# Column jobs of one to three blocks, longer zero runs and split blank copies in a graph layer with experts

## What was changed

`plan_columns` counts in blocks, no longer in pairs of blocks: a job covers two row tiles (windows 2a and 2a+1) by one to three blocks, and may reach up to the row just done, odd or even. Its model has other constants. The zero fill reads runs of 896 numbers in place of 224. The blank copies are 33 in place of 17, each half as large, and go out from chunk 5 in place of chunk 17. The first four w1 loads move to ScalarE's queue; a step's b2 has a semaphore of its own, for which only VectorE waits; gamma and beta are loaded behind the rows, into the room of `tot_all`.

```diff
+ZEROS = 7 * P
-MM = 0.436
+WIDE = 3
+BLOCK_US = 0.434
-POOL_T0 = 28.0
-LANDING = 12.0
-LATE = 24.0
+POOL_T0 = 38.0
+LANDING = 12.2
+ROWS_T0 = 177.0
+FULL = 26
...
-    free = 178.0
-    level = [a for a in range(PAIRS)]
+    def ready(w):
+        return POOL_T0 + POOL_US * (chunk_at(w + 1) if w + 1 < W else COLS) + LANDING
+
+    free = ROWS_T0
+    level = [2 * a for a in range(PAIRS)]
     after = []
     for w in range(W):
-        ready = POOL_T0 + POOL_US * chunk_at(w + 1) + LANDING
-        free = max(free, ready) + (W + w) * MM
+        free = max(free, ready(w)) + (W + w) * BLOCK_US
         jobs = []
-        until = POOL_T0 + POOL_US * (chunk_at(w + 2) if w + 2 < W else COLS) + LANDING + LATE
-        whole = (w + 1) // 2
-        while w + 1 < W:
-            b = min((level[a] for a in range(whole)), default=whole)
-            a = next((a for a in range(whole) if level[a] == b and b < whole), None)
-            if a is None or free + 4 * MM > until:
+        until = ready(w + 1) + (3.0 if w < FULL else 24.0) if w + 1 < W else 0.0
+        pairs = [a for a in range(PAIRS) if 2 * a + 1 <= w]
+        while pairs:
+            a = min(pairs, key=lambda a: (level[a], a))
+            n = min(WIDE, w + 1 - level[a])
+            if n <= 0 or (n < WIDE and w >= FULL):
                 break
-            jobs.append((a, b))
-            level[a] += 1
-            free += 4 * MM
+            took = 2 * n * BLOCK_US
+            if free + took > until:
+                break
+            jobs.append((a, level[a], level[a] + n))
+            level[a] += n
+            free += took
         after.append(jobs)
...
-def column_blocks(a, b):
+def column_blocks(a, s0, s1):
-    return [(v, [s for s in (2 * b, 2 * b + 1) if v <= s]) for v in windows_of(a)]
+    return [(v, range(max(s0, v), s1)) for v in windows_of(a)]
...
         def fill_window(eng, w):
             wait(eng, zeroed[w % ZS], 16 * (w // ZS))
-            eng.dma_start(adj_w[w, :, 0:W * P].rearrange("p (a b) -> p a b", b=224),
-                          over(zeros[:, :], 0, [[0, W * P // 224], [1, 224]])).then_inc(zeroed[w % ZS], 16)
+            eng.dma_start(adj_w[w, :, 0:W * P].rearrange("p (a b) -> p a b", b=ZEROS),
+                          over(zeros[:, :], 0, [[0, W * P // ZEROS], [1, ZEROS]])).then_inc(zeroed[w % ZS], 16)
-        def blank_slots(eng, e):
-            first, tiles = (e * CAP, CAP // P) if e < X else (X * CAP, SPARE)
+        def blank_slots(eng, k):
+            e, half = k // 2, CAP // P // 2
+            first, tiles = (e * CAP + (k % 2) * half * P, half) if e < X else (X * CAP, SPARE)
...
-                    if c - LEAD - 1 >= 12 and c - LEAD - 13 <= X:
+                    if c - LEAD - 1 < BLANKS:
                         act.wait_ge(blank_out, 48)
-                        blank_slots(act, c - LEAD - 13)
+                        blank_slots(act, c - LEAD - 1)
...
-            for s in range(4):
-                load_w1(s, expert_of(s))
...
-                sp.dma_start(b2_r[x8], b2[bass.ds(e, 1), :].partition_broadcast(P)).then_inc(xs_in[x8], 16)
+                sp.dma_start(b2_r[x8], b2[bass.ds(e, 1), :].partition_broadcast(P)).then_inc(b2_in[x8], 16)
...
             act.wait_ge(steps_ready, 1)
+            for s in range(4):
+                load_w1(act, s, expert_of(act, s))
...
-            def sum_column(q, a, b):
+            def sum_column(q, a, s0, s1):
                 slot = next_slot()
                 wait(pe, col_kept, q - CB + 1)
-                pe.wait_ge(y_kept, 2 * b + 2)
+                pe.wait_ge(y_kept, s1)
...
             def turn_xs(s):
-                pe.wait_ge(xs_in[s % XR], 32 * (s // XR + 1))
+                pe.wait_ge(xs_in[s % XR], 16 * (s // XR + 1))
```

More of the change, by code:

```diff
@@ L122 @@
 W2_Y = 8
-assert all(2 * max(a, n) >= 4 * W2_Y for a, n in enumerate(LEVEL))
+assert all(max(2 * a, n) >= 4 * W2_Y for a, n in enumerate(LEVEL))
 X = 16
@@ L128 @@
 CAP = -(-N // P) * P + P
+BLANKS = 2 * X + 1
+assert CAP // P % 2 == 0
 STEPS = (2 * N + X * (P - 1)) // P
@@ L165, in tok_shape @@
     return (LASTR if v[-1] == W - 1 else P), len(v)
-def column_blocks(a, b):
-    return [(v, [s for s in (2 * b, 2 * b + 1) if v <= s]) for v in windows_of(a)]
+def column_blocks(a, s0, s1):
+    return [(v, range(max(s0, v), s1)) for v in windows_of(a)]
 def last_blocks(a):
-    return [(v, max(v, 2 * LEVEL[a])) for v in windows_of(a)]
+    return [(v, max(v, LEVEL[a])) for v in windows_of(a)]
 def last_pieces(a):
@@ L292, in build @@
         step_row = used[0:1, 2 * P:4 * P].bitcast(I32)
+        gamma_sb = used[:, 4 * P:4 * P + D]
+        beta_sb = used[:, 4 * P + D:4 * P + 2 * D]
         idx_tmp = sb("idx_tmp", [P, 3, FIRST], I32)
         spare_at = sb("spare_at", [P, 2, FIRST], I32)
-        zeros = sb("zeros", [P, 256])
+        zeros = sb("zeros", [P, ZEROS])
         ident = sb("ident", [P, P])
@@ L311, in build @@
         bias_sb = sb("bias_sb", [P, D])
-        gamma_sb = sb("gamma_sb", [P, D])
-        beta_sb = sb("beta_sb", [P, D])
         gate_w_sb = sb("gate_w_sb", [P, DH, X])
@@ L354, in build @@
         gw_in = sem("gw_in")
+        affine_in = sem("affine_in")
         ends_copied = sem("ends_copied")
@@ L410, in build @@
         xs_in = sems("xs_in", XR)
+        b2_in = sems("b2_in", XR)
         w1_in = sems("w1_in", 4)
@@ L478, in piece_of, with expert_of, load_w1 @@
             return adj_w[v, :, s0 * P:s1 * P]
+        def expert_of(eng, s):
+            return eng.value_load(step_row[0:1, P + s:P + s + 1], min_val=0, max_val=X - 1)
+        def load_w1(eng, s, e):
+            eng.dma_start(w1_r[s % 4], w1[bass.ds(e, 1)].rearrange("e (k p) f -> p (e k) f", p=P)).then_inc(w1_in[s % 4], 16)
         def ring_count():
@@ L504, in _ @@
             sp.dma_start(gate_w_sb[:], gate_w.rearrange("(k p) e -> p k e", p=P)).then_inc(params_in, 16)
-            for target, row in ((bias_sb, gnn_bias), (gamma_sb, gamma), (beta_sb, beta), (gate_b_sb, gate_b)):
+            for target, row in ((bias_sb, gnn_bias), (gate_b_sb, gate_b)):
                 sp.dma_start(target[:], as_row(row).partition_broadcast(P)).then_inc(params_in, 16)
@@ L559, in _ @@
                     sp.dma_start(slot, piece_of(w, s, s + PIECE)).then_inc(arrived, 16)
-                for a, b in COLUMNS[w]:
+                for a, s0, s1 in COLUMNS[w]:
                     slot, arrived = next_slot()
-                    sp.dma_start(slot[:, 0:4 * P].rearrange("p (n k) -> p n k", n=2),
-                                 adj_w[2 * a:2 * a + 2, :, 2 * b * P:(2 * b + 2) * P].rearrange("n p k -> p n k")).then_inc(arrived, 16)
+                    sp.dma_start(slot[:, 0:2 * (s1 - s0) * P].rearrange("p (n k) -> p n k", n=2),
+                                 adj_w[2 * a:2 * a + 2, :, s0 * P:s1 * P].rearrange("n p k -> p n k")).then_inc(arrived, 16)
             for i, a in enumerate(ORDER):
@@ L569, in _ @@
                     sp.wait_ge(a_used, W * (W // PIECE) + sum(len(jobs) for jobs in COLUMNS))
+                    for target, row in ((gamma_sb, gamma), (beta_sb, beta)):
+                        sp.dma_start(target, as_row(row).partition_broadcast(P)).then_inc(affine_in, 16)
                 if i < X // 2:
                     sp.dma_start(w2_sb[:, 2 * i * FH:2 * (i + 1) * FH, :], w2[2 * i:2 * i + 2].rearrange("e (k p) d -> p (e k) d", p=P)).then_inc(w2_in, 16)
[L574 to L578, removed]
             sp.wait_ge(a_used, take())
             sp.wait_ge(steps_ready, 1)
-            for s in range(4):
-                load_w1(s, expert_of(s))
-            sp.wait_ge(slots_blank, 16 * (X + 1))
+            sp.wait_ge(slots_blank, 16 * BLANKS)
             for b in range(3):
@@ L588, in _ @@
                 at = sp.value_load(step_row[0:1, s:s + 1], min_val=0, max_val=NSLOT - P)
-                e = expert_of(s)
+                e = expert_of(sp, s)
                 x8 = s % XR
@@ L592, in _ @@
                 sp.dma_start(xs[x8], slot_in[bass.ds(at, P), :]).then_inc(xs_in[x8], 16)
-                sp.dma_start(b2_r[x8], b2[bass.ds(e, 1), :].partition_broadcast(P)).then_inc(xs_in[x8], 16)
+                sp.dma_start(b2_r[x8], b2[bass.ds(e, 1), :].partition_broadcast(P)).then_inc(b2_in[x8], 16)
                 if s >= 4:
                     sp.wait_ge(up_done, s - 3)
-                    load_w1(s, e)
+                    load_w1(sp, s, e)
             for u in range(4):
@@ L651, in _ @@
                                                 tot_all[:, col:col + 1], None).then_inc(put[c % 4], 16)
-            pool.wait_ge(slots_blank, 16 * (X + 1))
+            pool.wait_ge(slots_blank, 16 * BLANKS)
             for i in range(PAIRS):
@@ L736, in _ @@
                 act.wait_ge(blank_out, 48)
-                for e in range(X + 1):
-                    blank_slots(act, e)
+                for k in range(BLANKS):
+                    blank_slots(act, k)
             with act.Else():
@@ L793, in keep_h @@
             def keep_h(s):
```

(36 more changed lines are left out.)

## The computation

```python
def spmm(edge_src, edge_dst, edge_val, h):          # 206250 edges, sorted by dst
    msgs = edge_val[:, None] * h[edge_src]
    return jax.ops.segment_sum(msgs, edge_dst, num_segments=6250)
h = x; output = 0
for k in range(2):
    h = spmm(edge_src, edge_dst, edge_val, h)
    output = output + h @ W[k]
gnn = output + bias
...
# ffn, 16 experts, the best 2 of each row, F = 512
gate_logits = x @ gate_w + gate_b
topk_vals, topk_idx = jax.lax.top_k(gate_logits, 2)
h = relu(x @ w1[e] + b1[e]);  expert_out = h @ w2[e] + b2[e]
moe = sum over the two of softmax(topk_vals) * expert_out
return layernorm(x + moe) * gamma + beta
...
x = x + gnn(layernorm(x));  x = x + ffn(layernorm(x))     # x: 6250 x 256, float32
```

## The kernel as it stood

| | before |
|---|---|
| time, median of 3 | 3150.76 us |
| profiled execution | 3153.9 us, span 3152.0 us |
| PE busy | 2756.7 us (87%) |
| POOL busy | 1771.7 us (56%) |
| DVE busy | 1254.9 us (40%) |
| ACT busy | 363.9 us (12%) |
| column matmul records between the rows, L1273 | 1190, two for a block, 281.3 us |
| column matmul records behind the rows, L1286 | 1260, two for a block, 293.7 us |
| loads of `adj`, 448 KB / 256 KB | 422 at 4.9 us / 155 at 6.4 us |
| zero fills, 3136 KB | 45 by ScalarE at 19.3 us |
| blank copies, 6450 KB | 16 |

### Profiler output for the unedited kernel

One profiled execution on the slowest core, in us unless ns is written; L12 is line 12 of the kernel. 1 busy time (PEld: TensorE's weight loads), 2 busy tenths in 40 slices (PEclk: granted clock), 3 DMA queues, 4 the chain that ended last, 5 costly groups with the idle time before them and its releaser, 6 DMA issues.

```text
span 3152.0 us, 35665 instructions
## 1 busy us (share of the span) xinstructions
PE 2756.7 (87%) x11082; PEld 1936.5 (61%) x11082; DVE 1254.9 (40%) x3060; ACT 363.9 (12%) x950; POOL 1771.7 (56%) x1835
## 2 busy tenths in 40 slices
PE   3996678587887789899999999999889996999985
PEld 1475555364655556566555555444578886999974
DVE  7566433243443424434444433300144333333338
ACT  2600000000000000000000000000034342333330
POOL 4777777777777777777777777730022223332220
PEclk9998888798999899999999999999999997999998
DMA  9796456878888888875666665332355546888865
GB/s 269 150 334 219 150 183 203 291 268 302 313 298 311 289 304 315 298 237 171 184 179 179 184 177 141 83 85 82 130 180 166 169 133 201 247 247 249 249 203 195
DMA packets 490717, 675.29 MB, mean 214 GB/s; under 512 B 91640, under 2 KB 397509, under 8 KB 488098
## 3 DMA queue, kind: packets, MB, share of 16 engines
q1 hardware_dynamic: 230888, 367.72, 38.1%
q10 hardware_dynamic: 197546, 276.62, 25.8%
q0 software_dynamic: 62096, 28.66, 3.6%
HBM read 476.41 MB, written 304.14 MB: 248 GB/s over the span
## 4 chain that ended last, share of the span: by engine, by line
PE 79%; DMA 9%; issue 5%; DVE 3%; DVEq 1%; ACT 1%; ACTq 1%; SPq 0%; POOL 0%; POOLq 0%
PE row L1260 32%; PE row L1263 15%; PE col L1286 8%; DMA room<-adj 8%; PE col L1273 7%; PE row L1362 6%; PE col L1371 6%; PE row L1223 2%; DMA adj<-zeros 1%; PE eq L1353 1%; DVEq L1193 1%; PE row L1315 1%; DVE room L1201 0%; DVE stats L1174 0%; ACTq L687 0%
## 5 line engine op out<-in xcount | busy, mean ns | idle before, releaser
L650 POOL DMA_INDIRECT adj<-tot_all,idx_all x1612 | 1554.3, 964 | 526.4 <-issue 488.1
L1260 PE MATMUL row<-room 128*128 128x512 f32 x2352 | 1038.9, 602 | 136.9 <-issue 136.2
L1260 PEld LDWEIGHTS row<-room 128*128 128x128 f32 x2352 | 454.1, 194 | 695.2 <-issue 692.8
L1263 PE MATMUL row<-room 128*128 128x256 f32 x2450 | 539.7, 380 | 4.8 <-DMA room<-adj 4.8
L1263 PEld LDWEIGHTS row<-room 128*128 128x128 f32 x2450 | 467.5, 191 | 90.1 <-issue 28.5
L1007 DVE TENSOR_TENSOR room<-row,room 128x256 f32<-128x256 f32 x49 | 20.8, 425 | 974.6 <-PE row L1263 974.6
L1273 PE MATMUL col<-room 128*128 128x256 f32 x1190 | 281.3, 396 | 102.7 <-DMA room<-adj 94.0
L661 POOL DMA_INDIRECT slot_in<-room,pos_t x98 | 95.4, 974 | 440.3 <-DVE pos_t L1104 417.5
L1273 PEld LDWEIGHTS col<-room 128*128 128x128 f32 x1190 | 234.0, 199 | 147.4 <-DMA room<-adj 100.5
L667 POOL DMA_INDIRECT moe_out<-room x113 | 120.6, 1067 | 317.9 <-DVE room L1161 313.8
L1286 PE MATMUL col<-room 128*128 128x256 f32 x1260 | 293.7, 392 | 6.3 <-DMA room<-adj 5.5
(11 more groups left out here) (174 smaller groups left out, 1614.4 us busy)
## 6 DMA issues: line engine op xcount, KB each, us to landing
room<-adj SPq DMA_DIRECT2D x422, 448.0 KB, 4.9
adj<-zeros ACTq DMA_DIRECT2D x45, 3136.0 KB, 19.3
slot_in<-blank ACTq DMA_DIRECT2D x16, 6450.0 KB
room<-in_L_ffn_w SPq DMA_DIRECT2D x113, 512.0 KB, 4.4
room<-adj SPq DMA_DIRECT2D x155, 256.0 KB, 6.4
adj<-tot_all,idx_all POOLq DMA_INDIRECT x1612
room<-slot_in SPq DMA_DIRECT2D x113, 129.0 KB, 2.7
room<-in_L_ffn_b SPq DMA_DIRECT2D x113, 128.0 KB, 4.0
```

The source lines that it names most:

```text
L650: pool.indirect_dma_start(adj[:, :], bass.IndirectOffsetOnAxis(ap=idx_all[:, col:col + 1], axis=0), tot_all[:, col:col + 1], None).then_in ...
L1260: last = pe.matmul(row_bank[w % 2][:, :].rearrange("p (h d) -> p h d", h=2), block_, yz(s), start=(s == 0), stop=(s == W - 1))
L1263: last = pe.matmul(row_bank[w % 2][:, D:2 * D], block_, yz(s)[:, 1, :], start=(s == 0), stop=(s == W - 1))
```

## Timing with the edit

Slower: a run takes 11.2% more time than it did.

The changed kernel takes 3504.8 us (median of four, 3503.4 to 3506.8) against 3152.5 for the kernel before: 1.1118 times as long, 95% interval 1.1099 to 1.1137. The profiled execution took 3503.4 us, its span is 3501.5 us.

The account below looks back on a forecast made before the run. TensorE was taken as the engine ending last, losing time to waits for loads before the last row. Lag -93, remaining waits +8, first fill -3, expert stage -6 gave -94, so 3057 us, range 3032 to 3105.

Parts of the forecast that it names:

- Halving the copies and sending them earlier: Blank copies on the DMA engines: blamed load waits, not order, for row 48's lag; among the changes meant to save 93 us.
- the plan's lag: Row 48 behind GpSimd's last put: 24 us as the old plan meant, against 117 us in the kernel before.
- Filling gaps behind every row with small jobs: TensorE before the last row: odd windows and single blocks fill early gaps; among the changes taking lag 117 to 24, -93.
- Starting the blank copies twelve chunks earlier: Blank copies beside the first rows: part of the change meant to cut the lag, with no term of its own.
- Longer zero runs: First zero fill, 30.64 us before: runs four times longer make it a little faster, -3 us.
- What follows the last row: Stretch after the last row: keeps its length, as about 595 of 1225 column blocks are done before it, as now.
- The 6 us for the expert stage: Start of the expert stage: it no longer waits on b2, a wait of 11.6 us before; -6 us.
- The plan's gain itself: Row 48's lag behind the last put, before the last row: 117 us down to 24, -93 us.
- The way to slower: Early single-block loads, VectorE additions and blanks beside first rows hold TensorE; rows trail by 130 us, 3165 us; slower: 0.04.

## Review

### Why the prediction was wrong

The forecast was 3057 us, a gain of 94; the change costs 352. The main cause, shown by a run: the blank copies of `slot_in` go out as packets of 44032 B, 1.63 us each, 15 on each of a few DMA engines, and on those engines the loads of `adj` get one packet for each. With these copies cut into pieces of 8256 B on all 16 engines, and nothing else altered, the changed kernel takes 3110.0 us in place of 3504.8. A smaller share of the loss comes through ScalarE's own queue, where the edge numbers that VectorE needs are loaded behind these copies: 34 us by row 6, read from the trace.

- Halving the copies and sending them earlier was to shorten TensorE's waits for loads. This is the step that failed. The 117 us by which row 48 trails the last put were taken for waits that smaller copies would end: the forecast read the 30 us steps of the kernel before as too many bytes at once (302 GB/s, DMA share 0.86), so half the bytes at a time would be half the step. But a half copy uses half the engines: 75 packets in 25.8 us where the whole one has 150 in 26 to 35 us. The step stayed at 31 us and there were 33 copies for 17. Both the long packets and the few engines count: in packets of 8256 B, but still on five engines, the copies leave the kernel at 3331.4 us. Waits for column loads between rows rose from 94.0 to 394.2 us; the forecast had 8 us more than the plan's lag for them.
- Filling gaps behind every row with small jobs was to bring the lag of row 48 behind the last put, with 8 us for landing and load, from 117 us to 24, and the last put was to stay near 2083 us. Row 48 starts at 2556, 465 us behind the 2091 of the forecast, but the puts slipped along: the last one starts at 2427.3 us and the lag behind it is about 120 us, as before. With the copies cut 16 ways the puts are on time (2074.5) and the lag is 79 us, with the planning of before as well 45, so 24 was not reached there either. A job behind every row put column loads under every copy, where half the copies had fallen beside rows without any. With the copies of before put back the change still takes 3352.6 us, with the planning of before 3378.8, with both put back 3255.6: no single part is the loss. With only three-block jobs it takes 3296.0.
- Starting the blank copies twelve chunks earlier, and sending 33 for 17, was put at nothing in the sum. They also stand ahead of the edge numbers' loads in ScalarE's queue. VectorE waits 82.0 us for these, where it had not waited, and row 6 is already 34 us late. With only three-block jobs that wait is 346.9 us, with short packets on five engines 288.3, with the planning of before 199.1; with the copies on 16 engines, or put back as they were, there is none.
- Longer zero runs were counted as harmless and good for 3 us. The first fill did end sooner (GpSimd's first wait fell from 33.2 to 28.3 us). But with planning and copies as before the remaining parts, of which the zero runs are the large one, cost 105 us; the traces show the second copy of each pair moved from 48 us to 39 us behind the first, into the wait for column loads, and the step grow from 30 to 43 us. That one causes the other was read from the traces and not run alone. With the copies cut 16 ways this cost is gone: 3073.8 us with the long runs and the rest of the change, 3073.5 in the kernel before with the short ones.
- What follows the last row was to keep its length: right, 945.2 us for 944.0. The 6 us for the expert stage did not come; its first wait was for its rows instead (9.7 us for 11.6).
- The plan's gain itself: even with the copies out of the way the new planning is 36 us slower than the old, 3110.0 against 3073.8. Small jobs make the same column matmuls 30 us longer on TensorE, with 56 us more of waits for loads and 58 us less for windows beside. The forecast put 0.7 us of VectorE for each into its way to slower, not into its sum.
- The way to slower named the right parts, short load runs and copies beside the first rows, but with 3165 us and a chance of 0.04 it took rows to trail by 130 us. It missed that turns are shared by packet, not by byte, and that VectorE's index work stands behind late rows, so that GpSimd waited 365.7 us and could not run ahead.

The kernel before carried the same fault: with its own copies cut 16 ways, and nothing else, it takes 3073.5 us in place of 3151.4. Most of the gain that the forecast looked for, 78 of 94 us, lay there.

### What to carry to other kernels

Before a transfer is halved or moved, find how many DMA engines it uses and how long one of its packets is: here a copy whose slowest dimension was 25 or 50 and whose runs joined to 44 KB packets held the other queues on its engines for its whole length, and what stood behind it in its own queue as well. Give background copies a slowest dimension of 16 or a multiple, and pieces that cannot be joined into long ones; then compare the landing times of the same loads while it runs and after it (448 KB here: 25.8 and 3.4 us). Slow loads are not yet a lack of bandwidth, and jobs that fill gaps need their loads in time more than they need the gap.

### What the runs showed of the hardware

- Two queues take turns packet by packet even where the packets are as unequal as 512 B (27 ns) and 44032 B (1633 ns): equal counts in each 2 us, which is read as one DMA engine's turns, since the records name no engine. A load of 128 KB then takes 26.4 us (median); with the copies of before put back, beside fewer of them, 8.2 us.
- The Trainium skill, "DMA: Bandwidth & Descriptors", section "Queues, rings and completion order", has an engine drain a whole packet, typically some 9 to 17 descriptors, from one ring before it switches. The records here show single 44032-byte pieces alternate one for one with single 512-byte ones, so for copies from DRAM to DRAM with long runs the measurement gives a switch after each.
- An access pattern whose inner pieces are contiguous on both sides is joined and cut anew: 4 pieces of 33024 B per tile went out as 3 of 44032 B. With the dimension of 16 pieces outermost, or with one piece repeated in the source, the packets were the 8256 B that were named. Whether shorter pieces named in order would be joined too was not run.
